# A bilinear recommender tower on eight cores: 20 of 40 embedding fields by one-hot matmuls in place of 12

**Profiler page.** One profiled execution on the slowest core, in us unless ns is written; L12 is line 12 of the kernel. 1 busy time (PEld: TensorE's weight loads), 2 busy tenths in 40 slices (PEclk: granted clock), 3 DMA queues, 4 the chain that ended last, 5 costly groups with the idle time before them and its releaser, 6 DMA issues.

```text
span 142.3 us, 2615 instructions; the slowest of 8 cores (132.4 to 142.3 us)
## 1 busy us (share of the span) xinstructions
PE 104.1 (73%) x1124; PEld 55.4 (39%) x1124; DVE 80.8 (57%) x107; ACT 15.7 (11%) x33; POOL 54.8 (38%) x63
## 2 busy tenths in 40 slices
PE   0559708995097661988860898577689999999994
PEld 0524203552052330545420543333245565446880
DVE  0079995930447473668713475675375978981100
ACT  0470102010200001000100000500201003001133
POOL 2876018217475574747074746547200000000000
PEclk9999965899559999599998579999968999999999
DMA  2899999980000000001000100010000000000000
GB/s 45 215 214 231 293 310 296 341 262 15 14 14 12 14 13 10 9 9 16 9 9 9 14 13 11 9 14 14 9 0 0 5 0 0 5 0 5 0 0 0
DMA packets 6757, 8.75 MB, mean 61 GB/s; under 512 B 2133, under 2 KB 5326, under 8 KB 6618
## 3 DMA queue, kind: packets, MB, share of 16 engines
q1 hardware_dynamic: 4170, 7.08, 17.1%
q0 software_dynamic: 1792, 0.92, 4.7%
q10 hardware_dynamic: 784, 0.58, 1.5%
HBM read 8.58 MB, written 0.00 MB: 60 GB/s over the span
## 4 chain that ended last, share of the span: by engine, by line
PE 34%; DMA 24%; POOL 22%; issue 9%; DVE 6%; another core or an unknown queue 3%; ACT 1%; DVEq 0%
DMA rows<-cold_rows,idx 23%; POOL rows L321 21%; PE Y L370 12%; PE Z L388 10%; PE L L411 7%; DVE prod L574 4%; PE Y L411 3%; PE Y L422 2%; DMA idx_cold<-ids_cold 2%; DVE prod L564 1%; DVE prod L565 1%; PE Y L430 1%; ACT h L503 0%; ACT y_row L506 0%
## 5 line engine op out<-in xcount | busy, mean ns | idle before, releaser
L321 POOL DMA_INDIRECT rows<-cold_rows,idx x56 | 54.0, 965 | 43.6 <-DMA rows<-cold_rows,idx 31.7
L574 DVE TENSOR_TENSOR prod<-Y,xcols 128x1024 f32<-128x1024 f32 x42 | 49.4, 1216 | 21.6 <-PE Y L370 11.0
L370 PE MATMUL Y<-xcols,mats 32*128 32x256 f32 (+1 forms) x440 | 34.4, 449 | 26.7 <-DVE prod L574 18.7
L370 PEld LDWEIGHTS Y<-xcols,mats 32*128 32x128 f32 (+1 forms) x440 | 20.5, 195 | 39.4 <-issue 38.9
L388 PE MATMUL Z<-prod,sel 128*32 128x256 f32 x400 | 32.8, 419 | 2.4 <-issue 2.1
L388 PEld LDWEIGHTS Z<-prod,sel 128*32 128x32 f32 x400 | 12.2, 116 | 19.9 <-issue 12.2
L542 DVE TENSOR_SCALAR one<-idb,count 125x1024 f32<-125x1024 f16 (+2 forms) x34 | 17.7, 595 | 3.1 <-ACT idb L465 3.1
L411 PE MATMUL L<-z,w_sb 128*128 128x256 f32 x40 | 13.4, 435 | 0.0
L347 PE MATMUL L<-one,tab 125*32 125x256 f32 x132 | 11.9, 466 | 1.9 <-issue 1.9
L548 DVE STREAM_TRANSPOSE xcols<-rows 128x256 f32<-128x256 f32 x7 | 3.1, 439 | 14.6 <-DMA rows<-cold_rows,idx 14.6
L482 ACT ACTIVATE z<-Z 128x256 f32<-128x256 f32 (+1 forms) x7 | 2.7, 384 | 76.9 <-PE Z L388 59.9
(11 more groups left out here) (26 smaller groups left out, 24.6 us busy)
## 6 DMA issues: line engine op xcount, KB each, us to landing
w_sb<-w SPq DMA_DIRECT2D x1, 1792.0 KB
mats<-m_wide SPq DMA_DIRECT2D x1, 1216.0 KB
rows<-cold_rows,idx POOLq DMA_INDIRECT x56
mats<-m_wide SPq DMA_DIRECT2D x1, 896.0 KB, 11.0
tab<-tbl SPq DMA_DIRECT2D x7, 112.0 KB
mats<-m_wide SPq DMA_DIRECT2D x1, 576.0 KB, 8.2
w_sb<-w SPq DMA_DIRECT2D x1, 512.0 KB
tab<-tbl ACTq DMA_DIRECT2D x4, 112.0 KB
```

Source lines behind the costliest of these rows:

```text
L321: pool.indirect_dma_start(out=rows[:, c, k, :], out_offset=None, in_=cold_rows, in_offset=bass.IndirectOffsetOnAxis(ap=idx[:, n:n + 1], ax ...
L370: last = pe.matmul(Y[c:c + width, 2 * ((2 * s + pair) % RING) + bank, half * BLK:(half + 1) * BLK], mats[D * r:D * (r + 1), u * P + c:u * ...
L574: dve.tensor_tensor(prod[:, half, :, :].rearrange("p b (u c) -> p b u c", c=BLK), Y[:, pair:pair + 2, :].rearrange("p b (u c) -> p b u c", ...
```

**Starting point.**

- time before, median of 3 (lowest to highest): 145.79 us (145.37 to 146.16)
- profiled execution, its own time: 144.13 us
- its span on the slowest core (all cores): 142.3 us (132.4 to 142.3)
- busy: TensorE, VectorE, GpSimd, ScalarE: 104.1, 80.8, 54.8, 15.7 us
- gathers: count, mean of one on GpSimd, last start: 56, 965 ns, 99.9 us
- VectorE idle before turning a cold group: 14.6 us
- TensorE idle before pair matmuls, until products: 18.7 us

**Reference program.**

```python
e = jnp.stack([tbl_f[ids[:, f]] for f in range(40)], axis=1)      # 2048 x 40 x 32, written out per field
xi, xj = e[:, iidx, :], e[:, jidx, :]                             # 780 pairs of fields
z = jnp.einsum('bpd,pde,bpe->bp', xi, bilinear_matrices, xj)      # a 32 x 32 matrix for each pair
h = jnp.concatenate([z, dense_ctx], axis=1)                       # 780 + 16
h = jnp.maximum(h @ W_top1 + b_top1, 0.0)                         # 796 x 512
h = jnp.maximum(h @ W_top2 + b_top2, 0.0)                         # 512 x 256
y = h @ W_top3                                                    # 256 x 1
```

**Change tried.** Eight more fields, all with tables of 1250 rows, go from the cold to the hot list, as two waves of ten places. There are five cold groups in place of seven, and 40 gathers in place of 56. The second cold group's two bursts wait for counts of one-hots (13 and 18), where they waited for rows of earlier gathers. The new waves' tables are loaded ahead of the fourth and the fifth load of pair matrices, their ids are spread after the first wave's look-up, and their one-hots and look-ups are dealt out over steps 2 to 6. `idh` now shares its place with the tile after it.

```diff
-HOT = [(13, 15, 16, 18), (20, 21, 23, 25), (30, 33, 36, 38)]
+HOT = [(13, 15, 16, 18), (20, 21, 23, 25), (30, 33, 36, 38), (4, 5, 8, 9), (11, 12, 26, 37)]
...
-PER = {f: 10 if f == 38 else 8 for f in HOT_FIELDS}
+PER = {f: 10 if f in (4, 5, 8, 9, 11, 12, 26, 37, 38) else 8 for f in HOT_FIELDS}
...
-ORDER = [("hot", 0), ("cold", 0), ("hot", 1), ("cold", 1), ("hot", 2)] + [("cold", c) for c in range(2, len(COLD))]
+ORDER = [("hot", 0), ("cold", 0), ("hot", 1), ("cold", 1), ("hot", 2), ("hot", 3), ("cold", 2), ("hot", 4), ("cold", 3), ("cold", 4)]
...
-LOOK_AT = {i: need(GROUP_OF["hot", i]) for i in range(len(HOT))}
+HOTS_AT = {1: (2, 5, 10), 2: (3, 0, 5), 3: (3, 5, 10), 4: (4, 0, 5), 5: (4, 5, 10)}
+LOOKS_AT = {1: [(1, 0, 8), (2, 0, 5)], 2: [(2, 5, 10)], 3: [(3, 0, 5)], 4: [(3, 5, 10)], 5: [(4, 0, 5)], 6: [(4, 5, 10)]}
...
+FIRST_BURSTS = {0: 13, 4: 18}
...
-WAVE_PAIR = (0, 2, 1)
+WAVE_PAIR = (0, 2, 1, 0, 2)
+STAGED_BY = {2: 1, 3: 3, 4: 4}
...
             for k in range(2, len(LOADS)):
+                if k in (3, 4):
+                    load_tables(sp, k)
...
-                    if c > 0 and k % BURST == 0:
+                    if c == 1 and k in FIRST_BURSTS:
+                        pool.wait_ge(s_hot, FIRST_BURSTS[k])
+                    if c > 1 and k % BURST == 0:
                         b = c if k > 0 else c - 1
                         pool.wait_ge(s_rows[b], (k if k > 0 else KB) * DMA)
...
             def spread_ids(i):
+                if i >= 3:
+                    pe.wait_ge(s_idb, i - 2)
...
-                if i == len(HOT) - 1 and t0 == 0:
-
-                    pe.wait_ge(s_looked, 1)
+                if i in STAGED_BY and t0 == 0:
+
+                    pe.wait_ge(s_looked, STAGED_BY[i])
...
-            for i in range(len(HOT)):
+            for i in range(3):
                 spread_ids(i)
             look_up(0, 0, PLACES[0])
+            for i in range(3, len(HOT)):
+                spread_ids(i)
             for s in range(NS):
-                if s == LOOK_AT[1]:
-                    look_up(1, 0, PLACES[1])
-
-                    look_up(2, 0, SOON)
-                if s == LOOK_AT[1] + 1:
-                    look_up(2, SOON, PLACES[2])
+                for i, t0, t1 in LOOKS_AT.get(s, ()):
+                    look_up(i, t0, t1)
                 multiply(s)
...
-                    if first_place(i) + t == HOMES:
-
-                        dve.wait_ge(s_used, 1)
+                    for w in range(len(HOT)):
+                        if first_place(i) + t - HOMES == first_place(w) or t == t0 and first_place(w) < first_place(i) + t - HOMES < first_place(w + 1):
+                            dve.wait_ge(s_used, w + 1)
...
-                if s == 1:
-                    one_hots(2, SOON, PLACES[2])
+                if s in HOTS_AT:
+                    one_hots(*HOTS_AT[s])
```

More of the change, by code:

```diff
@@ L185, in tower @@
         idx = sb("idx", [P, len(COLD) * KB], I32)
-        idh = sb("idh", [len(HOT_FIELDS), BLK], I32)
         idh16 = sb("idh16", [len(HOT_FIELDS), BLK], F16)
@@ L190, in tower @@
         count = sb("count", [HP, len(set(PER.values())), max(PER.values())], F32)
+        with nc.sbuf_tensor("idh", [len(HOT_FIELDS), BLK], I32) as idh:
+            pass
         aside = sb("aside", [P, ASIDE, BLK], F32)
@@ L515, in _ @@
             save_columns(0)
+            spread_saved(3)
+            spread_saved(4)
             for s in range(NS):
-                for i in range(1, len(HOT)):
-                    if LOOK_AT[i] == s:
+                for i, _, t1 in LOOKS_AT.get(s, ()):
+                    if t1 == PLACES[i]:
                         save_columns(i)
```

**Effect.** Faster: a run takes 6.4% less time than it did.

| | before | after |
|---|---|---|
| time, median of 4 (lowest to highest) | 145.58 us (144.18 to 146.16) | 137.17 us (135.45 to 146.60) |
| ratio, 95% interval | | 0.936 (0.922 to 0.949) |
| profiled execution, its own time | 144.13 us | 137.71 us |
| its span on the slowest core | 142.3 us, core 3 | 135.5 us, core 1 |
| spans of cores 0 to 3 | 136.5 to 142.3 us | 127.5 to 135.5 us |

The kernel is 6.4% faster. Ratios leave out disturbed runs, in which some cores ran longer at a lower clock, while medians and ranges take in all runs.

A forecast was written before the change was run, and what follows sets the result against it. Gather waits were taken to bound the kernel before up to step 10, then TensorE. 58 us, 51 to 63 for steps 6 to 23 and 16.1 gave a 125 to 137 span; 132.5 plus 3.5 gave 136 us, range 129 to 142.5.

The forecast's parts named there:

- the 51 to 63 us allowed: Steps 6 to 23 of the changed kernel: 18 steps at 2.84 to 3.48 us each, with no gather late.
- its 125 to 137 us: Span of the changed kernel on the slowest core, forecast as 125 to 137 us, with 132.5 us taken as its middle.
- Its 3.5 us from span to time: Measured time was taken to stand 3.5 us over the span, which turned 132.5 us into 136 us.
- From there it goes at TensorE's pace: 14 steps to 126.19 us, 3.48 us each: Kernel before, from step 10 at 77.41 us: TensorE sets the pace, 3.48 us a step, 2.84 from 112.00 us on.
- Steps 1 to 5 end at 58 us: Changed kernel's early steps: second group's turn at 34 us plus 2.4 plus 4 x 5.4 us gives 58 us.
- Gathers off the path up to step 10: Kernel before waits for gathers up to step 10; after the change none is late past 58 us, third group landing near 47.
- Second group turned at 34 us: VectorE turns the second cold group at 34 us, before 37.66; bursts freed at about 16 and 20 us, tables crowding queues.
- One-hots at 0.60 us each: VectorE's one-hots: 13.10/22 = 0.60 us each, which dates the release of the second group's bursts.
- The 12 us of the forecast: VectorE time for the 20 added one-hots, five in each of steps 2 to 5: 12 us.
- the 5.4 forecast: VectorE's time for a step with one-hots: 3.0 + 2.35 = 5.4 us.
- 80 look-up matmuls, 4.7 us of TensorE: Added look-ups on TensorE: 80 matmuls, at 2.33 us per 40, cost 4.7 us.
- Tail: What follows the start of step 24, taken from the kernel before: 142.3 - 126.2 = 16.1 us.

**Why the prediction was right or wrong.**

The forecast was 136 us (129 to 142.5), faster; measured were 137.17 us, 0.936 of the time before. The total held, in part by luck, since misses in both directions made up for each other. On the slowest core step 6 opened 9.9 us later than forecast, and steps 6 to 23 took 51.5 us, the low end of the 51 to 63 us allowed. The forecast also started from 132.5 us as the middle of its 125 to 137 us, where the middle is 131. Its 3.5 us from span to time set the median of three runs against another execution's span: the profiled execution itself stood 1.8 us over its span before (144.13 and 142.3) and 2.2 us after (137.71 and 135.5).

- **Main cause.** On cores 0 to 3, which end last, the other engines are held up while GpSimd's gathers are in flight, and the change takes 16 of 56 gathers away, so that the last is issued at 71.8 us in place of 99.9. From step 10 to step 24 of 25, core 3 took 48.8 us before and 38.2 after. A part of that is the clock, 0.86 from 77 to 101 us before; core 2, whose clock was 1.00 there, took 44.5 us before and 38.2 after. Putting 16 gathers back that nobody uses brought the time to 146.35 us (143.88 to 150.06), with 143.81 for the kernel before beside it; leaving 16 out of the kernel before, whose last two cold groups then took earlier groups' rows, gave 135.08 us, 0.939 of the time. Plain copies of as many bytes by SyncE, and additions on GpSimd without any DMA, left these steps at 38.0 to 38.2 us on every core. What in a gather holds the others up stays open.
- **The step that failed: "From there it goes at TensorE's pace: 14 steps to 126.19 us, 3.48 us each".** This read steps 10 to 24 of the kernel before, on its slowest core, as bound by TensorE. It was not TensorE's pace. It was the pace beside gathers on that core, in part at a lowered clock: in the changed kernel the same steps took 2.7 to 2.8 us each on every core (38.1 to 38.6 us in all), and with 16 unused gathers added to it steps 6 to 15 took 35.3 us on core 1 where core 5 needed 23.9. The range of 51 to 63 us for steps 6 to 23 was spread by this; measured were 51.5 on core 1. The slowest core's rows alone could not show it; beside core 5 of the kernel before, with 40.8 us for steps 10 to 24, they would have.
- **Steps 1 to 5 end at 58 us.** Right on cores 4 to 7 (they opened step 6 at 58.1 to 59.2), 9.9 us short on the slowest core, which opened it at 67.89, after 4.37 us of idle time with no wait that the profile shows. Gathers are in flight there too, but no run took these away, so that they cause this delay is not shown. So the kernel's gain is not where the forecast put it: step 10 opens at 81.27 us on core 1, where it opened at 75.77 before.
- **Gathers off the path up to step 10.** No cold group is waited for after the second one: right. The third group, forecast to land near 47 us, had landed by 48.4 on core 1. On cores 4 to 7, where waits for rows had been 20.6 to 22.6 us in all and are 3.4 to 4.0 now, that is a gain; on cores 0 to 3 it was given back by the one-hots and the held-up steps.
- **Second group turned at 34 us.** 35.08 on core 1, 33.59 on core 5: right. Its bursts began at 17.55 and 23.11 us on core 1, where about 16 and 20 were forecast, and the added tables kept the DMA engines busy for some 10 us longer: their share from 30 to 40 us was 0.90 on core 1, and 0.22 on core 3 before. The earlier release is worth 5 us on cores 4 to 7: with the old release alone put back the group was turned at 39.16 on core 5, the spans of cores 4 to 7 grew from 122.9 to 124.1 us to 127.9 to 129.7, and the time came to 0.980 of the time before.
- **One-hots at 0.60 us each.** Too small: the 22 instructions in 13.10 us that it came from merged full ones with parts of 768 and 256 columns, and in the changed kernel 13.21 us made 19 places, 0.70 us each. The 20 added places are on the path: without them and their look-ups cores 4 to 7 ended 12 us earlier and the kernel took 131.56 us. The 12 us of the forecast are thus what they cost there, but by luck: 20 places at 0.70 are 14 us, and they fill some 2 us in which VectorE waits without them (four steps took 10.6 us on core 5 then, 22.7 with one-hots). A step with one-hots took 5.6 to 5.9 us on core 5 in place of the 5.4 forecast. VectorE's one-hots on core 1 by form (count, busy us, mean ns; a full one 750 ns from start to end, a part of 256 columns 366):

```profile
L552 DVE TENSOR_SCALAR one<-idb,count 125x1024 f32<-125x1024 f16 x36 | 24.5, 750 | 2.3 <-issue 2.3
...
L552 DVE TENSOR_SCALAR one<-idb,count 125x256 f32<-125x256 f16 x10 | 3.5, 366 | 0.0
```

- **80 look-up matmuls, 4.7 us of TensorE.** Half of what they are: each stands in the trace as two instructions. Look-ups into the tile `L` rose from 132 to 292 instructions, by 160, and on core 5 each 40 of them took 2.84 to 3.20 us in place of 2.33. No term of the sum came from this, as the one-hots on VectorE pace those steps.
- **Tail.** 16.1 us from the start of step 24 to the end (135.5 - 119.42): right.

The balance: 16 gathers fewer give about 9 us (143.81 to 135.08 by themselves), the one-hots that replace them cost 12 us on cores 4 to 7, and the earlier bursts pay about 5 of that back there. On the time the one-hots' price is less sure, some 4 to 6 us: the kernel without them took 131.56 us, which is 5.6 under 137.17 in another series, and 12.2 under the kernel before of its own series, where the whole change stands 8.4 under its own.

The Trainium skill's page "DMA: Bandwidth & Descriptors" says in the section "SWDGE vs HWDGE vs iDMA" that descriptors of DMAs issued from GpSimd are written by its software into rings in SBUF, and that DMAs issued from the sync and scalar queues never touch that path. The runs fit in that plain copies from SyncE cost the steps nothing (38.1 to 38.2 us on all cores) where gathers from GpSimd did; that the rings are what holds the others up is shown by no run here.

**What to carry to other kernels.**

A gather whose rows nobody waits for can still be on the path: price it by adding unused ones, or by leaving some out, not by the waits for it. Read a stretch on a fast core as well as on the slowest before calling its pace an engine's pace; a step that takes 2.7 us on one core and longer on another, at the same granted clock, is not bound by the engine. And when work is moved from gathers to VectorE, look at when the remaining early gathers start: here their earlier release paid back about 5 of the 12 us that the moved work cost on cores 4 to 7.

**What was not expected of the hardware.**

- Cores 0 to 3 lose time beside gathers and cores 4 to 7 don't: with 16 unused gathers added, the four ended 7 to 9 us later on cores 0, 1 and 3 and 4.6 us later on core 2 (127.5 to 136.1, 135.5 to 143.0, 133.6 to 141.3 and 129.9 to 134.5 us), the other four within 0.8 us of where they were.
- The loss appears first as idle time of VectorE and TensorE, up to 4.4 us at once in the changed kernel, whose releaser the profile doesn't know ("remote", "issue"); a product of two halves takes 2.36 us with and without it. Where TensorE stood, its matmuls could be longer for a while: on core 1 of the changed kernel it stood for 3.77 us, then the granted clock was 0.50 (1.2 GHz) from 69 to 72.5 us, and 16 pair matmuls took 2.09 us, 1.15 at 1.00 (2.4 GHz).
- Most of these idle times end when the rows of a burst have just landed. VectorE went on at 67.89 us on core 1 of the changed kernel, and GpSimd, which waited for the rows, began its next burst at 68.11; with the unused gathers it was 86.01 and 86.30, and before, on core 3, 89.69 and 89.96. No packet of the instruction queue moved from 63.5 to 68 us on that core 1, so a late fetch of instructions is not seen there.
- Neither 0.26 MB of copies in 128-byte pieces nor 4.39 us bursts of GpSimd's additions beside VectorE slowed steps 10 to 24 (38.0 to 38.2 us on all cores).
